# Six wide products, the carries and chunk 3's norm change places in a two-layer scan and expert kernel

## The diff under test

- Six of the 64 wide products (turns 5, 47, 52, 56, 59 and 62) are made by GpSimd, some turns ahead, from a row of B that is kept in DRAM and loaded over all partitions.
- GpSimd multiplies both halves of a turn by C in one instruction of 1024 columns instead of two of 512.
- ScalarE makes the carries, and none are made in the last chunk.
- The first two of nine weight splits are made by GpSimd before the recurrence, into tiles of their own.
- Chunk 3's norm goes from expert turns 11 to 19 to turns 28 to 39, chunk 2's routing weights are turned at 27 and 28 instead of 15 and 16, chunk 3's gating runs at 40 to 43 instead of 20 to 23, and its weights are turned at 45 and 46 instead of 28 and 29.

```diff
+GATING_AT = ((28, 29, 30, 31), (NQ + 1,) * 4, (NQ + 16, NQ + 17, NQ + 21, NQ + 25), (NQ + 40, NQ + 41, NQ + 42, NQ + 43))
 SIDE_AT = {
     "pe": by_turn(chain("pe", [(5, "m_half"), (6, "m_out"), (7, "centre_x"), (8, "centreF"), (9, "varF"), (13, "g_router")]),
                   [(18, "Du0", 1), (19, "Du1", 1), (34, "Du0", 2), (50, "Du0", LAST), (51, "Du1", LAST)],
-                  [(62, "g_router", 1), (45, "g_turn", 0), (NQ + 9, "g_turn", 1), (NQ + 15, "g_turn", 2), (NQ + 28, "g_turn", LAST)],
-                  [(NQ + 8, "m_half", LAST), (NQ + 8, "m_out", LAST), (NQ + 11, "centreF", LAST), (NQ + 13, "varF", LAST), (NQ + 17, "g_router", LAST)]),
+                  [(62, "g_router", 1), (45, "g_turn", 0), (NQ + 9, "g_turn", 1), (NQ + 27, "g_turn", 2), (NQ + 45, "g_turn", LAST)],
+                  [(NQ + 8, "m_half", LAST), (NQ + 8, "m_out", LAST), (NQ + 28, "centreF", LAST), (NQ + 30, "varF", LAST), (NQ + 37, "g_router", LAST)]),
     "act": by_turn(chain("act", [(2, "y_copy"), (6, "gam"), (7, "sqF"), (9, "rsF"), (11, "modF"), (12, "g_act"), (12, "x_hi")]),
-                   [(63, "g_act", 1), (46, "turned", 0), (NQ + 10, "turned", 1), (NQ + 16, "turned", 2), (NQ + 29, "turned", LAST)],
-                   [(NQ + 11, "sqF", LAST), (NQ + 14, "rsF", LAST), (NQ + 16, "modF", LAST), (NQ + 18, "g_act", LAST), (NQ + 19, "x_hi", LAST)]),
-    "dve": by_turn(chain("dve", [(10, "normF")]), [(NQ + 5, "gated", LAST), (NQ + 9, "x_mamba", LAST), (NQ + 15, "normF", LAST)],
-                   [(start + k // pace, f"gating{k}", i) for i, (start, pace) in enumerate(((28, 1), (NQ + 1, 4), (NQ + 6, 1), (NQ + 20, 1))) for k in range(4)]),
-    "pool": by_turn(chain("pool", [(1, "gated"), (7, "x_mamba"), (12, "x_lo")]), [(NQ + 20, "x_lo", LAST)]),
+                   [(63, "g_act", 1), (46, "turned", 0), (NQ + 10, "turned", 1), (NQ + 28, "turned", 2), (NQ + 46, "turned", LAST)],
+                   [(NQ + 29, "sqF", LAST), (NQ + 32, "rsF", LAST), (NQ + 35, "modF", LAST), (NQ + 39, "g_act", LAST), (NQ + 37, "x_hi", LAST)]),
+    "dve": by_turn(chain("dve", [(10, "normF")]), [(NQ + 5, "gated", LAST), (NQ + 9, "x_mamba", LAST), (NQ + 34, "normF", LAST)],
+                   [(turn, f"gating{k}", i) for i, turns in enumerate(GATING_AT) for k, turn in enumerate(turns)]),
+    "pool": by_turn(chain("pool", [(1, "gated"), (7, "x_mamba"), (12, "x_lo")]), [(NQ + 38, "x_lo", LAST)]),
...
+WD_FIRST = 2
+SPLIT_AT = {18 + 4 * k: k for k in range(WD_FIRST, WD_PARTS)}
+RAW_AT = {24 + 4 * k: k + 2 for k in range(WD_FIRST, WD_PARTS - 2)}
...
+POOL_DBU = {5: 2, 47: 43, 52: 48, 56: 53, 59: 56, 62: 59}
+BY_POOL = {ahead: q for q, ahead in POOL_DBU.items()}
+B_ROW_AT = {2: 47, 43: 52, 48: 56, 53: 59, 56: 62}
+DVE_TURNS = [q for q in range(NQ) if q not in POOL_DBU]
+
+
+def dbu_slot(q):
+
+    return DI * ((DVE_TURNS.index(q) - len(DVE_TURNS) + 1) % (DBU_RING // DI))
+
+
+def rows_at(q):
+
+    return [p for p in DVE_TURNS if p > 1 and q == (p - 1 if p <= ONE_BANK else p)]
...
+    add(pool, [(s, k) for k in range(WD_FIRST) for s in ("w_hi", "w_lo")], each_chunk("x_moe"), [("bc_lo", 0), ("du_0", 0), ("du_1", 0)])
...
+            if n == 1 and 1 < q and i <= LAST:
+                act.append((f"carry{NS // CARRY_TURNS - 1}", i - 1))
+            elif n % CARRY_TURNS == 1 and n > 1 and i < LAST:
+                act.append((f"carry{n // CARRY_TURNS - 1}", i))
+            pe += [("b0", 0), ("b1", 0)] if q == 0 else [(f"b{p % NS}", p // NS) for p in rows_at(q)]
...
-        if q + 1 < NQ:
+        if q + 1 < NQ and q + 1 not in POOL_DBU:
             dve.append((f"dbu{(q + 1) % NS}", (q + 1) // NS))
         if q < NQ:
             dve += [(f"st{n}_0", i), (f"st{n}_1", i)]
-            pool += [(f"sc{n}_0", i), (f"sc{n}_1", i)]
+            if q in BY_POOL:
+                pool.append((f"dbu{BY_POOL[q] % NS}", BY_POOL[q] // NS))
+            pool.append((f"sc{n}", i))
             if q in STEP_POOL:
                 pool.append(STEP_POOL[q])
             if q in LO_AT:
                 pool.append(("bc_lo", LO_AT[q]))
-            if n % CARRY_TURNS == CARRY_TURNS - 1:
-                pool.append((f"carry{n // CARRY_TURNS}", i))
...
+            def b_row(q):
+
+                j = list(POOL_DBU).index(q)
+                sp.wait_ge(b_rows_kept, 16 * NCH if j else 16)
+                if j:
+                    sp.wait_ge(*turn("dbu{}", list(POOL_DBU)[j - 1]))
+                sp.dma_start(B_ROW[:], b_rows[q:q + 1, :].partition_broadcast(P)).then_inc(b_loaded, 16)
...
+                pe.wait_ge(*upto(f"sc{n}", i))
                 for c in range(DI):
-                    pe.wait_ge(*upto(f"sc{n}_{c}", i))
                     mm(bank(c + 2 * (i % 2)), CORE_("eye"), PRC[:, (2 * q + c) % PR_RING, :], start=False, stop=(n == NS - 1)).then_inc(*done(f"y{n}_{c}", i))
...
+                if i == LAST:
+                    pe.wait_ge(*upto("g_turned", 2))
+                mm(var_bank(i), CORE_("mean"), ch(TF, i), start=True, stop=True).then_inc(*done("varF", i))
...
+                if q > 1 and n % CARRY_TURNS == 1 and (i < LAST or n == 1):
+                    carry(q - CARRY_TURNS)
+
+            def carry(q):
+
+                i, n = divmod(q, NS)
+                k, w = 2 * (n + 1 - CARRY_TURNS), 2 * CARRY_TURNS
+                act.wait_ge(*upto(f"st{n}_1", i))
+                A(CARRY[:, k:k + w], ST[:, k % ST_RING:k % ST_RING + w, N - 1], ACT.Copy).then_inc(*done(f"carry{n // CARRY_TURNS}", i))
...
+                r = DVE_TURNS.index(q)
+                if r >= DBU_RING // DI:
+                    dve.wait_ge(*turn("st{}_1", DVE_TURNS[r - DBU_RING // DI]))
+                tt(dbu_at(q), bank(b_bank(q)).unsqueeze(1).to_broadcast([P, DI, N]), DU[:, :, i * N:(i + 1) * N],
                    ALU.mult).then_inc(*done(f"dbu{n}", i))
...
+                        dve.wait_ge(*turn("sc{}", q - ST_RING // DI))
+                        if q - ST_RING // DI < LAST * NS:
+                            dve.wait_ge(*carried(q - ST_RING // DI))
+                    nc.vector.tensor_tensor_scan(ST[:, k % ST_RING, :], bank(6 + c), dbu_at(q)[:, c, :], CARRY[:, k:k + 1],
                                                  ALU.mult, ALU.add).then_inc(*done(f"st{n}_{c}", i))
...
+            pool.wait_ge(*upto("dispatch", NT - 1))
+            for k in range(WD_FIRST):
+                pool.wait_ge(wd_loaded[k], 16)
+                nc.gpsimd.tensor_scalar(first_parts[:, 0, wd_part(k), :], first_raw[:, wd_part(k), :], 1.0, None, ALU.mult).then_inc(*done("w_hi", k))
+                pool.wait_ge(*upto("w_hi", k))
+                nc.gpsimd.tensor_tensor(first_parts[:, 1, wd_part(k), :], first_raw[:, wd_part(k), :], first_parts[:, 0, wd_part(k), :].bitcast(f32),
+                                        ALU.subtract).then_inc(*done("w_lo", k))
...
             def times_c(q):
                 i, n = divmod(q, NS)
-                for c in range(DI):
-                    pool.wait_ge(*upto(f"st{n}_{c}", i))
-                    pool.wait_ge(c_loaded[q % C_RING], 16 * (q // C_RING + 1))
-                    if q >= LAG:
-                        pool.wait_ge(*turn(f"y{{}}_{c}", q - LAG))
-                    mul(PRC[:, (2 * q + c) % PR_RING, :], ST[:, (2 * q + c) % ST_RING, :], CBR[:, q % C_RING, :]).then_inc(*done(f"sc{n}_{c}", i))
+                a, b = (DI * q) % PR_RING, (DI * q) % ST_RING
+                pool.wait_ge(*upto(f"st{n}_1", i))
+                pool.wait_ge(c_loaded[q % C_RING], 16 * (q // C_RING + 1))
+                if q >= LAG:
+                    pool.wait_ge(*turn("y{}_1", q - LAG))
+                mul(PRC[:, a:a + DI, :], ST[:, b:b + DI, :], CBR[:, q % C_RING, :].unsqueeze(1).to_broadcast([P, DI, N])).then_inc(*done(f"sc{n}", i))
+
+            def dbu(q):
+
+                i, n = divmod(q, NS)
+                j = list(POOL_DBU).index(q)
+                pool.wait_ge(b_loaded, 16 * (j + 1))
+                pool.wait_ge(*upto("du_1", i))
+                if j:
+                    pool.wait_ge(*turn("st{}_1", list(POOL_DBU)[j - 1]))
+                mul(DBU_POOL, B_ROW[:].unsqueeze(1).to_broadcast([P, DI, N]), DU[:, :, i * N:(i + 1) * N]).then_inc(*done(f"dbu{n}", i))
...
-            def carry(q):
-
-                i, n = divmod(q, NS)
-                k, w = 2 * (n + 1 - CARRY_TURNS), 2 * CARRY_TURNS
-                nc.gpsimd.tensor_copy(CARRY[:, k:k + w], ST[:, k % ST_RING:k % ST_RING + w, N - 1]).then_inc(*done(f"carry{n // CARRY_TURNS}", i))
```

More of the change, by code:

```diff
@@ L91 @@
 WD_PARTS, WD_STEP = 9, 6
-SPLIT_AT = {18 + 4 * k: k for k in range(WD_PARTS)}
-RAW_AT = {24 + 4 * k: k + 2 for k in range(WD_PARTS - 2)}
+WD_FIRST = 2
+SPLIT_AT = {18 + 4 * k: k for k in range(WD_FIRST, WD_PARTS)}
+RAW_AT = {24 + 4 * k: k + 2 for k in range(WD_FIRST, WD_PARTS - 2)}
 CARRY_TURNS = 2
@@ L120, in b_before @@
 def b_before(q):
-    return next((p for p in range(q - 1, -1, -1) if b_bank(p) == b_bank(q)), None)
```

(65 more changed lines are left out.)

13 lines of the change are left out of this document (2 added, 11 removed).

## The computation

```python
def step(state, inp):                      # state: 256 channels x 16
    dt_t, u_t, b_t, c_t, g_t = inp
    decay = jnp.exp(dt_t[..., None] * a_base[None] * (0.5 + g_t)[..., None])
    state = decay * state + dt_t[..., None] * b_t[:, None, :] * u_t[..., None]
    y_t = jnp.sum(state * c_t[:, None, :], axis=-1) + D_param * u_t
    return (state, y_t)
...
y = y * _silu(zb)
x = x + ga * jnp.einsum('ble,de->bld', y, out_proj_w)
h = _layernorm(x, axis=-1) * (1 + cb) + sb
...
scores = jax.nn.sigmoid(jnp.einsum('bsd,ed->bse', h, gate_w))
# the best 8 of 16 experts by scores + expert_bias; their scores, normalised, are `combine`
h = jax.nn.silu(hg) * hu                   # of each expert
y = jnp.einsum('bsei,edi->bsed', h, w_down), weighted by combine, plus the shared expert
```

## The kernel as it stood

| | before |
|---|---|
| median of 3 runs | 624.01 us (623.42 to 625.42) |
| profiled execution | 625.73 us, span 623.9 us, mean clock 0.968 |
| TensorE busy | 554.7 us, 89% |
| VectorE busy | 521.5 us, 84% |
| ScalarE busy | 367.8 us, 59% |
| GpSimd busy | 403.9 us, 65% |

### Profiler output for the unedited kernel

The page is one execution under the profiler, slowest core; times in us unless marked ns, Lnnn a source line. Parts: engine busy times, 40 slices in busy tenths (PEclk is TensorE's granted clock), DMA queues, the critical chain, the costliest instruction groups (busy, mean ns, idle before and its releaser), DMA issues.

```text
span 623.9 us, 6691 instructions
## 1 busy us (share of the span) xinstructions
PE 554.7 (89%) x1866; PEld 311.0 (50%) x1866; DVE 521.5 (84%) x716; ACT 367.8 (59%) x622; POOL 403.9 (65%) x354
## 2 busy tenths in 40 slices
PE   6899998999999988978778778779979989999997
PEld 2443342576677632423222333334435667888885
DVE  0799997647879898999999999999997978766664
ACT  4843367876032598658656555665565586755553
POOL 2668884640001201799999999999867657766664
PEclk9799998998999997999979899999998999999999
DMA  7000004600220003122212322322312534434330
GB/s 267 0 1 1 1 1 156 273 0 2 68 69 1 1 3 123 61 75 77 77 58 93 108 94 95 110 97 69 99 60 75 186 118 134 158 114 146 110 110 17
DMA packets 23796, 51.59 MB, mean 83 GB/s; under 512 B 2896, under 2 KB 3184, under 8 KB 23248
## 3 DMA queue, kind: packets, MB, share of 16 engines
q1 hardware_dynamic: 23760, 51.17, 24.5%
HBM read 49.83 MB, written 1.33 MB: 82 GB/s over the span
## 4 chain that ended last, share of the span: by engine, by line
PE 52%; DVE 22%; POOL 9%; issue 8%; ACT 7%; DMA 1%; DVEq 0%; SPq 0%; POOLq 0%; ACTq 0%
PE ps L1200 19%; DVE arena L2165 9%; POOL arena L2245 7%; PE ps L1135 5%; DVE arena L2140 4%; PE ps L866 2%; PE ps L989 2%; PE ps L820 2%; PE ps L972 2%; PE ps L821 2%; PE ps L784 2%; DVE arena L1851 1%; PE ps L879 1%; PE ps L1028 1%; PE ps L905 1%
## 5 line engine op out<-in xcount | busy, mean ns | idle before, releaser
L2245 POOL TENSOR_TENSOR arena<-arena 128x512 f32<-128x512 f32 x184 | 227.2, 1259 | 38.5 <-DVE arena L2165 21.0
L2165 DVE TENSOR_TENSOR_SCAN arena<-ps,carry,arena 128x512 f32<-128x512 f32 x128 | 156.4, 1263 | 0.0
L1666 ACT ACTIVATE ps<-arena,abase 128x512 f32<-128x512 f32 x128 | 88.2, 691 | 85.9 <-DVE arena L2165 85.8
L1135 PE MATMUL ps<-arena,core 128*128 128x512 f32 x256 | 128.1, 618 | 11.4 <-POOL arena L2245 10.6
L1200 PE MATMUL ps<-x_parts,w_hi 128*128 128x512 f32 x272 | 108.2, 424 | 18.4 <-ACT arena L1700 6.5
L2401 POOL TENSOR_TENSOR h_lo<-arena,h_hi 128x512 fp32r<-128x512 f32 x68 | 88.7, 1305 | 48.3 <-ACT h_hi L1716 48.2
L2140 DVE TENSOR_TENSOR arena<-ps,arena 128x1024 f32<-128x1024 f32 x64 | 76.8, 1201 | 6.3 <-PE ps L1240 6.3
L1135 PEld LDWEIGHTS ps<-arena,core 128*128 128x128 f32 x256 | 48.5, 197 | 60.3 <-POOL arena L2245 33.5
L1200 PEld LDWEIGHTS ps<-x_parts,w_hi 128*128 128x128 f32 x272 | 51.2, 188 | 46.4 <-issue 13.6
L2233 DVE TENSOR_TENSOR ps<-ps,arena 128x512 f32<-128x512 f32 x55 | 38.3, 696 | 26.5 <-PE ps L1200 25.5
L1200 PE MATMUL ps<-x_parts,wD 128*128 128x512 f32 x136 | 53.9, 396 | 0.0
(11 more groups left out here) (277 smaller groups left out, 1007.1 us busy)
## 6 DMA issues: line engine op xcount, KB each, us to landing
arena<-c_rows SPq DMA_DIRECT2D x64, 256.0 KB, 3.1
arena<-weight_rows SPq DMA_DIRECT2D x64, 256.0 KB, 3.2
arena<-in_wB SPq DMA_DIRECT2D x2, 2048.0 KB, 12.5
arena<-in_wD SPq DMA_DIRECT2D x8, 384.0 KB, 4.1
arena<-in_cstB SPq DMA_DIRECT2D x1, 1368.0 KB, 5.8
wC<-in_wC SPq DMA_DIRECT2D x1, 1056.0 KB, 16.9
x<-in_x SPq DMA_DIRECT2D x4, 256.0 KB, 4.8
arena<-slot_rows SPq DMA_DIRECT2D x4, 256.0 KB, 3.6
```

The costliest lines, as they stand in the source:

```text
L1135: mm(bank(c + 2 * (i % 2)), CORE_("eye"), PRC[:, (2 * q + c) % PR_RING, :], start=False, stop=(n == NS - 1)).then_inc(*done(f"y{n}_{c}", i))
L1666: A(bank(6 + c), ch(DTG[:, c, :], i), ACT.Exp, scale=ABASE[:, c * NS + n:c * NS + n + 1]).then_inc(*done(f"dec{n}_{c}", i))
L2165: nc.vector.tensor_tensor_scan(ST[:, k % ST_RING, :], bank(6 + c), DBU[:, (2 * q + c) % DBU_RING, :], CARRY[:, k:k + 1], ALU.mult, ALU.add ...
L2245: mul = lambda o, a, b: nc.gpsimd.tensor_tensor(o, a, b, ALU.mult)
```

## Timing with the edit

Change in run time: -0.86%.

The changed kernel takes 619.48 us (median of 13, 616.87 to 622.67) against 625.42 us of the kernel before, timed beside it (13 runs, 623.42 to 626.94): ratio 0.9914, 95% interval 0.9896 to 0.9932, which is 5.4 us less; the two medians differ by 5.9 us. The profiled execution took 622.43 us, span 620.4 us, mean clock 0.967; it is one of the longer ones.

A forecast was written before the change was run, and what follows sets the result against it. VectorE was taken to set the second recurrence's pace and TensorE the end in the expert turns. The terms summed as 624.0 - 4.5 (recurrence) - 3 (expert turns) = 616.5 us, range 611 to 622 us.

The forecast's parts named there:

- Six products off VectorE: Second recurrence: six wide products of 1.204 us leave VectorE, which sets the pace; 7.2 us at most, 4 to 5 us counted.
- The cap that the forecast set: End of the recurrence, 440 to 481 us: TensorE's 5.7 us free limit what the five late products (6 us) bring.
- The norm in turns 28 to 46: Expert turns: chunk 3's norm and gating move to turns where TensorE has no idle time; about 3 us back.
- The mechanism: Expert turns, 480 to 540 us: TensorE waits 4.2 us for VectorE's weighted product behind norm and gating; most should come back.
- GpSimd had to be relieved to take the six products: Recurrence: six products cost GpSimd 14 us; carries (6 us), splits (4 us) and merged C products (12 us) make room.
- an estimate of 2.34 us: GpSimd's product of 1024 columns, estimated from its products of 512 and 768 columns (1.266 and 1.804 us).
- The way to a slower kernel named in the forecast: GpSimd's 1024-column product costs twice 1.266 us or more, late ones hold others up: 3 to 5 us lost; slower 0.08.
- a late routing weight: Expert turns: chunk 3's routing weights, turned five turns before first use, come late for TensorE; part of the slower case.
- Two weight splits: Recurrence: GpSimd loses two weight splits of 1.804 us there, counted as 4 us of its relief.

## Afterwards

### Why the prediction was right, and what it left out

The kernel took 619.48 us, ratio 0.9914 (0.9896 to 0.9932), where 616.5 us with a range of 611 to 622 us had been forecast: 5.4 us less than before instead of 7.5. The main cause of the gain is what was named: six wide products left VectorE and the norm left the crowded expert turns. With the six products put back alone the kernel took 623.66 us (ratio 0.9974), with the norm put back alone 622.24 us (0.9966), where the kernel before took 625.02 us beside them.

- Six products off VectorE, forecast 4 to 5 us: measured 0.9974 - 0.9914 = 0.0060 of 625 us, 3.8 us, open by about 1.7 us either way. The cap that the forecast set, TensorE's 5.7 free us between 440 and 481 us, was also right. With the weight splits late and the rows of B spread one turn earlier VectorE ended its scans at 470.1 us, with the splits late alone at 471.9 us; then it waited 4.0 instead of 1.4 us for TensorE, and the kernel took 615.75 against 615.97 us: nothing gained.
- The norm in turns 28 to 46, forecast 3 us: 3.3 us by putting it back (0.0052 of 625 us), 3.1 us by the move alone (622.34 us, ratio 0.9951). The mechanism was right in part. Most of TensorE's 4.2 us of waits for the weighted product was to come back; over the whole expert stretch they fell only to 3.2 us. Of the 2.0 us that the changed kernel's trace shows between the first expert product and the last matmul, 1.1 us are TensorE's idle time (4.36 to 3.24 us). What shortens the rest is not shown. A rival that the forecast did not have is the clock: with the norm put back alone it fell to 0.50 for some 6 us behind such a wait, and the stretch took 141.4 us, against 139.1 us in the kernel before, where it stayed at 1.00 behind an equal wait. That the 3 us came as forecast may then be partly luck.
- GpSimd had to be relieved to take the six products: for the largest part of the relief, the merged C products (one instruction for both halves), that was not needed. GpSimd's product of 1024 columns took 2.366 us against an estimate of 2.34 us, but with the C products in two instructions again, some 10 us more for GpSimd, the kernel took 617.66 us (0.9903), no slower than merged. Whether the carries and the splits had to leave was not tested. The way to a slower kernel named in the forecast, a product of twice 1.266 us or more and a late routing weight, did not open: the product was cheaper, and no engine waits for the weight in the trace.
- Two weight splits were counted only as 4 us that GpSimd loses in the recurrence. This is the term that was missing: where they went they hold VectorE up by 2.3 us. Beside them two pairs of VectorE's place products (one-input products of 512 columns that fill the tile `place`) took 2.33 and 2.71 us instead of 0.88 us each. With the splits 40 us later the pairs took 0.88 us, and the kernel 615.97 us against 618.78 us unedited on the same chip (ratios 0.9865 and 0.9918). With only their subtractions moved the 2.3 us were gone too, but the kernel took 620.35 us (0.9915): a subtraction then held another product for 1.4 us, and the clock drop told below was in that trace. So the time of the whole kernel does not follow the 2.3 us alone.

The terms add up within the noise. Merged products, carries and splits without the other two parts took 626.62 us (ratio 1.0011, 0.9987 to 1.0035), no change that is clear of noise; the six products took 3.8 us off and the norm 3.1 us, against 5.4 us measured. In that run the recurrence was 3.0 us shorter and began 3.0 us later. Which of the carries, the earlier rows of B in its first half, the missing splits or a higher mean clock (0.99 instead of 0.97) shortened it was not separated.

The held place product agrees with the Trainium skill, "SBUF — State Buffer", section "Who interferes with whom": a VectorE `tensor_scalar` can run in a mode that takes a second pair of ports, which VectorE shares with GpSimd, and whoever issues first holds that pair for its whole instruction while the other is blocked. The trace agrees for GpSimd's two-input subtraction (a place product started at 182.42 us ended at 184.44 us, 0.28 us after the subtraction). It differs for the one-input copy: beside it the place pair took 0.87 us in one run, and in the changed kernel a place product took 1.04 us beside a copy, half a microsecond too long, but ended at 180.95 us, 1.3 us before the copy did. The kernel before had shown the effect already: a place product at 203.08 us took 1.50 us and ended 0.28 us after one of GpSimd's two-input sums, so the trace of before could have warned of the new place.

One thing stays open. TensorE waits 3.2 to 3.4 us for ScalarE's copy of a gate product near 410 us in the changed kernel, with the splits late and with the norm put back alike. In the changed kernel the granted clock is then 0.50 for some microseconds; in the other two it stays at 1.00 (windows behind the wait, first the changed kernel, then splits late, then the norm put back):

```profile
414.00:418.00 4.00, 3.27 (x6) 1.87 (x7) 1.65 (x3) 2.50 (x6) 4.00 (x3) 0.50 0.30 105
```

```profile
412.00:416.00 4.00, 4.00 (x14) 2.10 (x14) 2.96 (x3) 2.00 (x5) 4.00 (x3) 1.00 0.21 73
```

```profile
414.00:418.00 4.00, 4.00 (x14) 2.11 (x13) 3.07 (x3) 2.01 (x5) 4.00 (x3) 1.00 0.20 68
```

That is 1.2 instead of 2.4 GHz, and VectorE's next row of B comes late: the part from the first scan to the first expert product takes 229.5 us in the first trace and 225.7 us in the two others. The third has the early splits and the same recurrence as the first, so the splits alone do not bring the drop, and one and the same recurrence differs by 3.8 us between two traces, about what the six products are worth. The thirteen executions of the changed kernel spread over 5.8 us (616.87 to 622.67), the five with late splits over 3.2 us (615.5 to 618.69). Why the clock falls in one and not in another after the same wait was not settled, how often it falls was not counted, and how much of the 2.8 us it makes was not separated either.

### What to carry to other kernels

Work moved to an idle engine is free only if it does not hold up the engine it runs beside: look up what else runs in the new place, instruction by instruction, and compare their durations in both traces. When an engine that sets the pace is relieved, find the next one before counting the whole saving: here TensorE took over after some 4 us. Put each part of a combined change back alone; the parts here were worth 3.8 us, 3.1 us and nothing clear of noise, which the total does not tell. And compare traces at the same granted clock: the same recurrence took 229.5 us with a drop and 225.7 us without.

### What the runs showed of the hardware

- A GpSimd subtraction with two inputs (1.8 us) held VectorE's one-input product of 512 columns until 0.28 us after its own end: 2.02 us instead of 0.48 us at 182.42 us in the changed kernel, and 1.98 instead of 0.55 us for a product of 512 columns at 216.92 us with the subtractions moved. In the kernel before a two-input sum of 512 columns did the same (1.50 us at 203.08 us, 0.28 us past the sum's end).
- A one-input GpSimd copy of the same 768 columns (2.1 to 2.6 us) did not hold VectorE in this way everywhere. Beside one, a place product took 0.48 us in three places with the subtractions moved and 0.47 us in one of the changed kernel (at 181.07 us); it took 1.04 and 0.77 us in two other places of the changed kernel (179.91 and 181.74 us), and another product took 1.02 instead of 0.55 us with the splits late (216.84 us).
- After an idle time of TensorE of 3.18 us the granted clock was 0.50 from 414 to 418 us in one kernel. After 3.37 us it was 1.00 from 412 to 416 us in another that differs only in work 200 us earlier, and after 3.35 us it was 1.00 from 414 to 418 us in a third whose work up to there is the first one's. After a wait of 1.91 us it was 0.50 from 508 to 514 us in that third kernel and 1.00 from 513 to 519 us in the kernel before.
